# Float16 parts for the heads of q and k, shorter roots, and a reordered bridge in a transformer block

### What is the reference?

```python
h = _layernorm(x) * (1 + ca) + sa
q, k, v = heads(h @ Wq.T), heads(h @ Wk.T), heads(h @ Wv.T)
q, k = _rms_norm(q), _rms_norm(k)                  # by head
y = softmax(q @ k.T * scale) @ v
vn = v / max(norm(v), 1e-12)
y = y - sum(y * vn) * vn
x = x + ga * (y @ Wo.T)
h = _layernorm(x) * (1 + cb) + sb
w = _top_p_weights(softmax(h @ router_w.T), 0.9)
for e in range(8):
    out = out + (silu(h @ gate_w[e].T) * (h @ up_w[e].T)) @ down_w[e].T * w[:, e:e + 1]
x = x + gb * out
```

### What does the change do?

- `parted`, `qT` and `kT` become float16. Heads are scaled by 4096 ahead of the split, and the exponential's scale takes it back. The blocks are turned by a product with a float16 identity instead of a float32 transpose.
- The reciprocal roots take two steps, the second of higher order: 9 operations in the place of 11, with a factor of 0.375 put into the uses.
- The copy of v goes from VectorE to ScalarE; the doubling of parts of the first batch's first two tiles goes from GpSimd to ScalarE.
- In the last batch's steps the list of the first early expert is summed a little sooner and read by itself, `turn(0)` moves from step 15 to 14, and `turn_h` moves behind the value sums of its step.
- In the bridge some operations of VectorE, ScalarE and TensorE change places.
- The walk's loop over an expert's items from the fourth on skips its unused turns in another order and counts items in a register.

```diff
-        parted = heads_only.enter_context(nc.sbuf_tensor("parted", [P, TT, HG, PARTS, D], F32))
+        parted = heads_only.enter_context(nc.sbuf_tensor("parted", [P, TT, HG, PARTS, D], F16))
-        qT = att("qT", [P, 2, PAIRS, N], F32R)
-        kT = att("kT", [P, 2, GP, N], F32R)
+        qT = att("qT", [P, 2, PAIRS, N], F16)
+        kT = att("kT", [P, 2, GP, N], F16)
...
 def last_others(a):
-                    first = eng.value_load(meta[0:1, 3, e:e + 1], min_val=EARLY + a + 1 - end, max_val=EARLY + ITEMS)
-                    with eng.Fori(a, end) as i:
-                        with eng.If(n + i > end + a - 1):
-                            body(e, False, first + i)
+                    turns = end - a
+                    with eng.register() as item:
+                        eng.reg_mov(item, before + a)
+                        with eng.Fori(0, turns) as i:
+                            with eng.If(n > (i + turns - 3) % turns + a):
+                                body(e, False, eng.snap(item, min_val=EARLY + a, max_val=EARLY + ITEMS))
+                                eng.reg_add(item, item, 1)
...
 GpSimd
-            for tt in range(TT):
+            for tt in (2, 3):
                 double_parts(0, tt)
...
             gather(1)
+            pool.wait_ge(listed0, EXPERTS0)
             read_list(2)
...
 ScalarE
+            def take_v(n, tiles):
+                for tt in tiles:
+                    act.wait_ge(qkv_sb, n * TT + tt + 1)
+                    ...
+                    act.copy(v_aug[:, n % 2, tt, :, 0:D], qkv[:, tt, HG * D:].rearrange("p (h d) -> p h d", d=D)).then_inc(v_copied, 1)
...
+            for tt in range(2):
+                q, k = parted[:, tt, 0:H, :, :], parted[:, tt, H:HG, :, :]
+                act.wait_ge(lo_done, tt + 1 + 1)
+                act.copy(q[:, :, 1:3, :], q[:, :, 0:4:3, :]).then_inc(parts0_done, 1)
+                act.copy(k[:, :, 1, :], k[:, :, 3, :]).then_inc(parts0_done, 1)
+                act.copy(k[:, :, 2, :], k[:, :, 0, :]).then_inc(parts0_done, 1)
+            take_v(0, range(TT))
...
-                                   scale=ATT_SCALE).then_inc(probs_done, 1)
+                                   scale=ATT_SCALE / QK_UNIT ** 2).then_inc(probs_done, 1)
...
                     elif gk == 3:
                         take_qkv(b + 1, (0, 1))
+                        take_v(b + 1, (0, 1))
                     elif gk == 4:
                         take_qkv(b + 1, (2, 3))
+                        take_v(b + 1, (2, 3))
...
                 copy_list(0)
                 round_hidden(2, 0)
+                gate(3, 0)
                 round_hidden(2, 1)
-                gate(3, 0)
                 gate(3, 1)
...
 VectorE, reciprocal_roots
-                for step in range(3):
-                    t = y * y; t = t * -0.5 * z; y = (t + 1.5) * y      (one operation each)
+                t = y * y; t = t * -0.5 * z; y = (t + 1.5) * y
+                t = y * y; t = t * z; t = (t - 10 / 3) * t; y = (t + 5) * y
...
-                dve.tensor_copy(v_aug[:, parity, tt, :, 0:D], v).then_inc(v_done, 1)
...
-                dve.tensor_copy(hi.bitcast(F32R), qk).then_inc(hi_done, 1)
+                dve.tensor_copy(hi, qk).then_inc(hi_done, 1)
-                dve.tensor_tensor(lo.bitcast(F32R), qk, hi, ALU.subtract).then_inc(lo_done, 1)
+                dve.tensor_tensor(lo, qk, hi, ALU.subtract).then_inc(lo_done, 1)
...
                 early_rows(0)
                 early_rows(1)
+                take_early_list(0)
                 take_sums(LAST, 1)
-                take_early_lists()
+                take_early_list(1)
...
                 rows_of_places(0)
+                take_weights(3)
                 product(2, 0)
+                split_weight(1, 1, 2)
                 product(2, 1)
                 output(1, 1)
-                take_weights(3)
-                rows_of_places(1)
-                split_weight(1, 1, 2)
                 split_hidden(2, 0)
+                product(3, 0)
                 split_hidden(2, 1)
-                count_items()
-                product(3, 0)
+                rows_of_places(1)
                 product(3, 1)
-                tiles_of_places(EXPERTS0, E)
+                count_items()
                 split_input(4)
                 take_weights(4)
+                tiles_of_places(EXPERTS0, E)
...
 TensorE, turn_q (and turn_k in the same way)
-                        mm = pe.transpose(q_ps(n, tt, half)[:, r * P:(r + 1) * P],
-                                          parted[:, tt, at:at + 2, :, :].rearrange("p j s d -> p (j s d)"), ident[:, :])
+                        mm = pe.matmul(q_ps(n, tt, half)[:, r * P:(r + 1) * P],
+                                       parted[:, tt, at:at + 2, :, :].rearrange("p j s d -> p (j s d)"), ident_h[:, :],
+                                       start=True, stop=True)
...
 TensorE, last_body
-                    else:
-                        pe.wait_ge(listed0, 1)
-                        turn(0)
                     if gk == 2:
                         turn_outputs(p, False)
...
+                    elif gk == 11:
+                        list_early(0)
+                    elif gk == 14:
+                        pe.wait_ge(listed0, 1)
+                        turn(0)
+                    weigh_values(LAST, parity, gk)
+                    if gk == 0:
+                        turn_y(p, G - 1, False, True)
                     elif gk == 6:
                         turn_h(p, 0, False)
                         turn_h(p, 1, False)
-                    weigh_values(LAST, parity, gk)
...
                     elif gk == 11:
-                        list_early(0)
                         list_early(1)
...
                 gate_up(3, 1, 1)
-                list_tokens(1)
                 pe.wait_ge(w_ready, 6)
                 downs(2, 1, js=(0,))
+                list_tokens(1)
                 turn(4)
```

More of the change, by code:

```diff
@@ L53, in adaln_block @@
     YROWS = 32
+    ROOT = 0.375
+    QK_UNIT = 4096.0
     S = 2
@@ L92, in adaln_block @@
         ident = sb("ident", [P, P])
+        ident_h = sb("ident_h", [P, P], F16)
         minus_half = sb("minus_half", [P, NT])
@@ L100, in adaln_block @@
         token = sb("token", [P, NT, E], F16)
-        token_f = sb("token_f", [P, NT, E])
+        token_f = sb("token_f", [P, TILES0, EXPERTS0])
         from_last = sb("from_last", [P, NT, E])
@@ L184, in adaln_block @@
         h_sel = sb("h_sel", [P, S, ROW])
-        qT = att("qT", [P, 2, PAIRS, N], F32R)
-        kT = att("kT", [P, 2, GP, N], F32R)
+        att("ahead_of_q", [P, PAIRS * N], F16)
+        qT = att("qT", [P, 2, PAIRS, N], F16)
+        kT = att("kT", [P, 2, GP, N], F16)
+        att("ahead_of_probs", [P, 3, 2 * GP * N], F16)
         probs = att("probs", [P, 4, R, N])
@@ L214, in adaln_block @@
         psM = ctx.enter_context(nc.psum_tensor("psM", [P, 2, 512], F32))
-        awake_in = sem("awake_in")
         c_in, wmod_in, wmod_rest_in, wattn_in, wrest_in, x0_in, x1_in, x_in, x2_out, others_landed, all_landed = sems(
@@ L220, in adaln_block @@
         w_loaded = [sem(f"w_loaded{n}") for n in range(3)]
-        (zeroed, ident_done, v_ones, consts, silu_step, modc_ps, modc_done, modr_ps, row_copied, mod_out, gates_in, mod_in, gate_step,
+        (zeroed, ident_done, ident_h_done, v_ones, consts, silu_step, modc_ps, modc_done, modr_ps, row_copied, mod_out, gates_in, mod_in, gate_step,
          modr_done) = sems(
-            "zeroed ident_done v_ones consts silu_step modc_ps modc_done modr_ps row_copied mod_out gates_in mod_in gate_step "
+            "zeroed ident_done ident_h_done v_ones consts silu_step modc_ps modc_done modr_ps row_copied mod_out gates_in mod_in gate_step "
             "modr_done")
@@ L231, in adaln_block @@
             "newton_step v_done w_ordered normed hi_done lo_done parts_done q_turned k_turned trq_done tr_done trk_done")
+        v_copied, parts0_done = sems("v_copied parts0_done")
         (scores, probs_done, pv_done, y_sb, yback_ps, rden_done, yn_done, prod_done, dots_done, along_done, y_done) = sems(
@@ L273, in down_rows, with early_list_ps @@
             return (psY, psM)[j][:, 1, 0:C] if last else psY[:, 0, j * C:(j + 1) * C]
+        def early_list_ps(e):
+            return psM[:, 0, 256 + e * SLOTS0:256 + (e + 1) * SLOTS0]
         def list_ps(e):
@@ L447, in _ @@
             pool.iota(token[:, :, :], [[P, NT], [0, E]], base=0, channel_multiplier=1, **small).then_inc(consts, 1)
-            pool.iota(token_f[:, :, :], [[P, NT], [0, E]], base=0, channel_multiplier=1, **small).then_inc(consts, 1)
+            pool.iota(token_f[:, :, :], [[P, TILES0], [0, EXPERTS0]], base=0, channel_multiplier=1, **small).then_inc(consts, 1)
             pool.iota(from_last[:, :, :], [[-P, NT], [0, E]], base=T - 1, channel_multiplier=-1, **small).then_inc(consts, 1)
@@ L588, in take_qkv @@
                         act.wait_ge(lo_done, n * TT + 1)
```

(85 more changed lines are left out.)

### What does the profiler show before the change?

The page is one execution under the profiler, slowest core; times in us unless marked ns, Lnnn a source line. Parts: engine busy times, 40 slices in busy tenths (PEclk is TensorE's granted clock), DMA queues, the critical chain, the costliest instruction groups (busy, mean ns, idle before and its releaser), DMA issues. The chain is left out here.

```text
span 490.3 us, 10014 instructions
## 1 busy us (share of the span) xinstructions
PE 457.1 (93%) x3466; PEld 349.2 (71%) x3466; DVE 334.5 (68%) x790; ACT 258.9 (53%) x358; POOL 199.1 (41%) x235
## 2 busy tenths in 40 slices
PE   7978989998999999999999799999989999999992
PEld 7373343454535445345899799989979999999992
DVE  3597786499767976768898768557437585665542
ACT  3237878767776788677452245344226353524230
POOL 4142033013100200004235667566756666676755
PEclk8899999999999999999999899999999999999998
DMA  8601203901010100223334547757537556565443
GB/s 258 225 1 45 87 2 30 128 16 43 2 45 1 44 1 11 79 87 111 109 127 114 128 92 171 198 111 192 89 68 177 131 128 158 117 119 111 78 77 45
DMA packets 30785, 46.01 MB, mean 94 GB/s; under 512 B 3588, under 2 KB 22276, under 8 KB 30728
## 3 DMA queue, kind: packets, MB, share of 16 engines
q0 software_dynamic: 11936, 22.50, 25.9%
q1 hardware_dynamic: 18792, 22.77, 14.1%
HBM read 34.44 MB, written 12.93 MB: 97 GB/s over the span
## 5 line engine op out<-in xcount | busy, mean ns | idle before, releaser
L645 ACT ACTIVATE probs<-psS 128x1024 f32<-128x1024 f32 x128 | 123.1, 1028 | 21.4 <-PE psS L1487 21.1
L1730 PE MATMUL psS<-hs_hi,w_hi 128*128 128x256 f32 x400 | 113.1, 283 | 3.0 <-issue 2.3
L1730 PE MATMUL psS<-hs_lo,w_hi 128*128 128x256 f32 x400 | 112.4, 281 | 0.0
L1730 PE MATMUL psS<-hs_hi,w_lo 128*128 128x256 f32 x400 | 112.3, 281 | 0.0
L506 POOL DMA_INDIRECT out<-y_sel,idx_out x44 | 76.7, 1744 | 35.8 <-DVE y_sel L1293 22.7
L1730 PEld LDWEIGHTS psS<-hs_hi,w_hi 128*128 128x128 f32 x400 | 75.3, 188 | 4.1 <-issue 4.1
L1730 PEld LDWEIGHTS psS<-hs_lo,w_hi 128*128 128x128 f32 x400 | 75.3, 188 | 0.0
L1730 PEld LDWEIGHTS psS<-hs_hi,w_lo 128*128 128x128 f32 x400 | 75.3, 188 | 0.0
L492 POOL DMA_INDIRECT h_sel<-h_rows,idx_in x50 | 55.8, 1115 | 43.7 <-DVE sel L1259 19.3
L1594 PE MATMUL psY<-probs,v_aug 128*32 128x512 f32 x512 | 68.2, 605 | 0.0
L697 ACT ACTIVATE silu_g<-psS 128x512 f32<-128x512 f32 x50 | 29.8, 598 | 59.2 <-PE psS L1730 58.8
(11 more groups left out here) (224 smaller groups left out, 736.7 us busy)
## 6 DMA issues: line engine op xcount, KB each, us to landing
w_in<-gateT SPq DMA_DIRECT2D x8, 512.0 KB, 4.8
w_in<-upT SPq DMA_DIRECT2D x8, 512.0 KB, 4.5
w_in<-downT SPq DMA_DIRECT2D x8, 512.0 KB, 4.7
h_rows<-h_nat SPq DMA_DIRECT2D x4, 528.0 KB, 3.1
x_all<-x SPq DMA_DIRECT2D x4, 512.0 KB, 5.2
h_rows<-mod_table POOLq DMA_DIRECT2D x4, 512.0 KB, 15.0
out<-x_all SPq DMA_DIRECT2D x4, 512.0 KB, 2.9
mod_rows<-mod_table SPq DMA_DIRECT2D x3, 512.0 KB, 5.7
```

The source lines that it names most:

```text
L645: act.activation(probs[:, gk % 4, 2 * pair:2 * pair + 2, :], psS[:, pair, :, :], ACT.Exp, scale=ATT_SCALE).then_inc(probs_done, 1)
L1730: mm = pe.matmul(ps[:, i * SW:(i + 1) * SW], w, v[:, k, :], start=at == 0, stop=at == 3 * KC - 1)
```

### How long did it take before?

| | |
|---|---|
| median of three runs | 490.3 us (489.61 to 491.2) |
| profiled execution, its own time | 491.9 us |
| its span in the trace | 490.3 us |
| TensorE (PE) busy | 457.1 us, 93% |
| VectorE (DVE) busy | 334.5 us, 68% |
| ScalarE (ACT) busy | 258.9 us, 53% |
| GpSimd (POOL) busy | 199.1 us, 41% |
| first scores start | 35.9 us |
| last scores start | 224.8 us |
| walk ends, last scatter follows | about 485 us |

### What did the forecast say?

The prediction took TensorE's own work to bound attention from the second batch on. It summed 490.3 - 5.5 (turns) - 1.5 (scores) - 1.0 (setup) - 1.3 (bridge) = 481.0 us, range 474.5 to 486.5.

### Did it help?

The kernel now needs 2.5% less time.

The kernel takes 477.56 us (median of four runs, 476.06 to 480.0) against 489.96 us for the kernel before (489.25 to 491.2): 12.4 us less, a ratio of 0.9749 (0.9703 to 0.9795). The forecast was 481.0 us, with a range of 474.5 to 486.5.

What follows compares the result with a forecast made beforehand.

Steps and rivals of the forecast that it cites:

- TensorE as the bound of attention: Attention from the second batch on: TensorE busy 46.28 of 48.00 us and 50.01 of 52.00 us, savings nearly one for one.
- the forecast's discount on its work: Three loops hiding the next batch's heads: 7.9 us of TensorE's work goes, 5.5 us counted, as other engines' waits appear.
- The turns: Three loops hiding the next batch's heads: float16 products at 75 ns replace float32 transposes; 7.9 us of work, 5.5 us counted.
- the row it was taken from: Profile row behind the 75 ns: a float16 product with a new 128x128 weight each time, 1.7 / 24 = 71 ns.
- The scores: Scores' 51.6 us: the same 512 columns stream, only weight loads get shorter; 1.5 us counted.
- The roots: Ahead of the first scores: two dependent operations of 0.26 us each go, about 0.3 us with the step between them.
- VectorE's free quarter: Two stretches of attention from the second batch on: VectorE, like ScalarE, has about a quarter free.
- The copies of v: Attention: no gain counted; named only in the slower case, as delaying ScalarE's exponentials.
- The setup: Ahead of the first scores: shorter roots and two tiles of copies moved from GpSimd to ScalarE, 1 us together.
- The bridge: Turns of gathered rows wait 3.8 us for DMA; earlier first list and new order may give back 1.3 us, neighbouring waits included.
- nothing from the loop: The walk: its new loop form is counted as nothing.
- The way to a slower kernel: Attention's loop: TensorE may stand for the gather, v copies delay exponentials, waits eat the turns' gain; near 493 us, slower 0.07.

### Why was the prediction right, and where it missed?

**The main cause.** Of the 12.4 us, 8.1 us hang on the float16 parts: with the parts, the turns and the scores in float32 again and all else new, the kernel took 485.65 us instead of 477.56 us; at one granted clock it is about 7.0 us, an estimate from a straight line through the spans and mean granted clocks of 43 executions. In attention, where most of it lies, they are worth 5.9 us by the traces. The rest comes from a shorter chain on VectorE, from the order at attention's end and from the loop of the walk.

**TensorE as the bound of attention** held. It was busy for 96% there before the change and for 92 to 93% after it. This is also why the forecast's discount on its work was too small: once 14.3 us of work were gone, 5.9 us came back as waits.

**The turns: 75 ns each, 7.9 us of work, 5.5 us of time.** The unit was right: 77 ns for q and 100 ns for k as busy time over count, 7.1 us of work in attention. There is some luck in it, as the row it was taken from streams 4 columns and a turn streams 128. The Trainium skill, TensorE: Matmul & The Clock Gate, section Back-to-back issue gap, gives about 81 ns for matmuls of 128 columns each with a weight load of its own. From start to start inside a run of eight the trace has 56 ns, which is shorter, and the trace decides. What the turns were worth was over-sized: with the turns alone in float32 again the kernel took 480.71 us, and attention grew by 2.6 us.

**The scores: only weight loads get shorter, 1.5 us.** The mechanism was right and its size wrong. Loads fell from 183 to 93 ns, and in each step about the difference of one load came off: two pairs of scores back to back held TensorE for 0.66 us and now for 0.54 us, a lone pair behind a wait for 0.43 and 0.32 us. That is 7.8 us of work in attention, five times the estimate. Time followed by 2.6 us only (with the scores alone in float32r again the kernel took 479.78 us). In a step without side work TensorE needs 0.66 us for scores and 1.00 us for value sums (0.54 and 1.00 us after), and ScalarE 2 x 1.03 us for the two exponentials: there, what TensorE saves it waits. The Trainium skill, same page, section Weight-path perf modes — Fast Weight Load (FWL) and DoubleRow, says that a full 128-column weight load of a type other than float32 loads about twice as fast; 183 against 93 ns agrees.

Too much for the turns and too little for the scores nearly cancelled: 7.0 us forecast, 5.9 us measured in attention. That their sum came out close is luck.

**The roots: 0.3 us, ahead of the first scores alone.** This step failed. Already by the forecast's own row two operations of 0.26 us in a chain are 0.5 us and not 0.3. With three steps again the kernel took 479.69 us, 2.1 us more, and the trace fell back by 0.6 us, two operations of 0.29 us from start to start, in each of the three batches that carry the next one's heads. The forecast read VectorE's free quarter as slack. But it is not free in the middle of a batch: from the value sums through the roots, the splits and the residual, VectorE works without a gap (in the second batch's attention from 93.5 us to beyond 110 us), and TensorE's turns come right behind it.

**The copies of v: not counted, save as a risk for ScalarE.** The term was left out for the same reason. With them on VectorE again the kernel took 481.23 us and attention 2.0 us more. On ScalarE they cost nothing that is seen: TensorE's waits ahead of the scores are 8.1 us with them there and 7.7 us without.

The forecast's terms add up to 9.3 us, and 12.4 us were measured. Roots and copies of v, 1.8 and 2.0 us of attention when each alone is put back, are the likely gap, but that is not shown. The two were never put back together, and with the heads in float32 and both of them new only about 2 us of attention were left to them.

**The setup: 1.0 us.** The trace shows 3.8 us, of which about 1.8 us is half clock in the traced execution of before. From the second half of the first projection to the first scores, where none of the traces ran at half clock, it took 18.23 us before and 16.32 us after. It took 17.12 us with the turns in float32 again, 16.76 us with the roots in three steps again and 16.75 us with the copies of v on VectorE again. So the float16 turns, which the forecast counted only in the three loops that hide the next batch's heads, are worth 0.8 us here, and the roots and the copies of v 0.4 us each. What the first tiles' copies on ScalarE gave was not tried.

**The bridge: 1.3 us, and nothing from the loop.** With the old order of early list, bridge and loop the kernel took 479.22 us: 1.7 us. The size was close, the place was not: it lies in the last steps of attention, in the hand-over to the first early item (1.71 us against 2.43 us) and 0.6 us in the loop. The 3.8 us of waits for gathered rows did fall to 0.8 us, though they were 2.0 us with the old order put back, and others took their place in the bridge, such as 2.1 us for VectorE ahead of a gate product.

**The way to a slower kernel**, TensorE standing in attention for the first gathered rows, did not come about. In the trace of the kernel after, the early turn found its rows there. But the wait that it was built on is real: with the roots in three steps, the heads in float32 and the copies of v on VectorE the same turn stood for its rows for 0.2, 0.4 and 0.9 us. So the earlier place of this turn has little room.

### What carries over to other kernels?

Ask of a slack engine not how busy it is in a stretch but whether the bounding engine's next work comes at the end of one of its unbroken chains; two short operations in such a chain came out of the time in full, three times over. Work taken off the bounding engine is worth least in the steps that another engine already paces, so price a saving step by step and not by its sum. Before calling weight loads hidden, look at how long a product holds the engine when it stands alone behind a wait: a narrower type may pay through the load alone. And when parts are undone one by one, do not add up what they cost: the steps that one part shortens may be those that another one paces.

### What did the runs show of the hardware?

- A score matmul over 64 rows and 512 columns took 494 ns in float32r and 386 ns in float16 (medians). A lone pair of them behind a wait held TensorE for 0.43 and 0.32 us, two pairs back to back for 0.66 and 0.54 us, and each of these differences is about that of one weight load, 183 against 93 ns.
- Blocks of 128x128 turned in runs of eight followed each other by 56 ns as float16 products with the identity and by 109 ns as float32 transposes (medians, start to start); as busy time over count it is 77 and 135 ns.
- The granted clock fell to half for short stretches at different places in different executions of these kernels, in the setup, in attention or in the bridge; one of about 7 us in the setup before was worth about 1.8 us, as much as some of the parts that were tested.
